# Mixing matrix worked out at the head of the second gather's stage, and the last relation table of each layer stored in four column groups

### Which function is being tuned?

```python
xn = _layernorm(x)
# relational graph layers, twice: a table of 8 relations per node, then a gather by edge
for l in range(2):
    W = einsum('rb,bio->rio', coeffs[l], bases[l])
    h = einsum('ni,rio->rno', x_l, W)               # the table: 3125 x 8 rows of 256
    msg = h[edge_type, src] * deg_inv[dst][:, None]
    x_l = segment_sum(msg, dst) + x_l @ self_loops[l]   # relu after l = 0
# linear attention on xn
dots = einsum('bhnd,bhne->bhde', k, v)              # summed over all nodes
out = einsum('bhnd,bhde->bhne', q, dots) / N
mixed = out @ w_out + b_out
x = x + x_l + mixed
```

### What was edited?

The call of `mix_pe` and `mix_dve` for the first block moves from the end of the second stage to the head of the third, ahead of VectorE's first masks there; with it goes VectorE's wait for the last store. The last tile's table is stored by `store_last_table`, which waits for each column group's copy by itself and sends the group in two transfers (112 and 13 rows of 512 columns), eight in all in place of two. In the first stage SyncE issues them, in the second ScalarE.

```diff
+        def store_last_table(e, l, stored, copied):
+
+            t = TILES - 1
+            dst = rows_of(t, rel_table[l], RELS)
+            e.wait_ge(stored, 32 * t + 64)
+            for c in range(4):
+                e.wait_ge(copied[c], t + (TILES * l + 2))
+                for a, b in zip(SPLIT, SPLIT[1:]):
+                    e.dma_start(dst[a:b, 512 * c:512 * (c + 1)], hst[a:b, t % 2, 512 * c:512 * (c + 1)]).then_inc(stored, 16)
...
-                with e.Fori(FIRST + UNROLL + 2, TILES) as t:
+                with e.Fori(FIRST + UNROLL + 2, TILES - 1) as t:
                     store_table(e, 0, t, s_hstored, s_hcopied, t)
+                store_last_table(e, 0, s_hstored, s_hcopied)
                 e.wait_ge(s_recs_out, 16)
                 e.wait_ge(s_wall_in, 256)
-                e.wait_ge(s_hstored, 32 * TILES + 64)
+                e.wait_ge(s_hstored, 32 * TILES + 160)
...
-                e.wait_ge(s_h1stored, 32 * TILES + 64)
+                e.wait_ge(s_h1stored, 32 * TILES + 160)
...
                 copy_groups(TILES - 1)
-                store_table(e, 1, TILES - 1, s_h1stored, s_hcopied, TILES - 1)
+                store_last_table(e, 1, s_h1stored, s_hcopied)
...
-                e.wait_ge(s_bw_in, 32)
-                mix_pe(e, 0, 3)
...
-                e.wait_ge(s_h1stored, 32 * TILES + 64)
-                mix_dve(e, 0, 3)
...
                 e.sem_inc(s_y, 1)
+                e.wait_ge(s_bw_in, 32)
+                mix_pe(e, 0, 3)
                 e.matmul(later_ps, zeros[0:1, 0:ROWS], zeros[0:1, 0:1].broadcast_to([1, TILES]), start=True, stop=False,
...
+                mix_dve(e, 0, 3)
                 build_onehots(e, g2, 0, ch)
                 split_biases(e, ch)
```

### Where does the old version spend its time?

One profiled execution on the slowest core, in us unless ns is written; L12 is line 12 of the kernel. 1 busy time (PEld: TensorE's weight loads), 2 busy tenths in 40 slices (PEclk: granted clock), 3 DMA queues, 4 the chain that ended last, 5 costly groups with the idle time before them and its releaser, 6 DMA issues. The chain is left out here.

```text
span 2338.5 us, 36481 instructions
## 1 busy us (share of the span) xinstructions
PE 1936.6 (83%) x9089; PEld 1448.7 (62%) x9090; DVE 1095.3 (47%) x3172; ACT 359.3 (15%) x875; POOL 1364.9 (58%) x1417
## 2 busy tenths in 40 slices
PE   2899869989998975888889897598898888769991
PEld 0444446667666654777777676465555776568981
DVE  5422245445444432554566567465553554431214
ACT  0211111111111100111111113111110000013330
POOL 0000077777777737777777772677777777425541
PEclk7899979999999997999999998799998898879996
DMA  9747444445444434333333333533333333412226
GB/s 221 201 138 235 144 125 142 148 154 154 136 151 143 139 116 134 102 102 100 104 102 102 101 102 107 188 104 101 104 104 98 119 104 110 140 33 67 70 67 189
DMA packets 124599, 292.39 MB, mean 125 GB/s; under 512 B 27938, under 2 KB 66140, under 8 KB 117585
## 3 DMA queue, kind: packets, MB, share of 16 engines
q0 software_dynamic: 65376, 178.61, 26.2%
q1 hardware_dynamic: 43770, 70.03, 10.4%
q10 hardware_dynamic: 15328, 42.27, 5.8%
HBM read 218.25 MB, written 72.55 MB: 124 GB/s over the span
## 5 line engine op out<-in xcount | busy, mean ns | idle before, releaser
L338 POOL DMA_INDIRECT whole<-rel_table,row_idx x832 | 825.5, 992 | 301.4 <-issue 246.8
L412 PE MATMUL bank<-whole 128*125 x2700 | 670.1, 407 | 153.7 <-SPq L346 132.4
L412 PEld LDWEIGHTS bank<-whole 128*125 128x125 f32 x2700 | 527.7, 200 | 276.8 <-issue 185.4
L338 POOL DMA_INDIRECT whole<-row_table,row_idx x416 | 413.3, 993 | 190.0 <-issue 120.5
L364 DVE TENSOR_TENSOR whole<-iota_t,dst_of 128x750 f32<-128x750 f32 x225 | 200.1, 938 | 87.5 <-PE bank L412 58.2
L706 PE MATMUL bank<-whole,xts 128*125 128x512 f32 x400 | 178.1, 598 | 5.6 <-POOL xts L583 5.6
L973 PE MATMUL bank<-split 128*125 128x512 f32 (+1 forms) x750 | 169.9, 383 | 1.0 <-DVE split L1019 1.0
L973 PEld LDWEIGHTS bank<-split 128*125 128x125 f32 x750 | 132.7, 186 | 39.6 <-issue 11.6
L1516 POOL DMA_INDIRECT side<-row,aux x58 | 56.1, 967 | 153.4 <-PE bank L1718 94.6
L583 POOL COPY xts<-xnt 128x250 f32 x25 | 9.7, 395 | 231.5 <-PE bank L706 156.9
L706 PEld LDWEIGHTS bank<-whole,xts 128*125 128x125 f32 x400 | 75.6, 190 | 94.2 <-issue 87.3
(11 more groups left out here) (318 smaller groups left out, 2235.8 us busy)
## 6 DMA issues: line engine op xcount, KB each, us to landing
rel_table<-hst SPq DMA_DIRECT2D x25, 896.0 KB
rel_table<-hst ACTq DMA_DIRECT2D x25, 896.0 KB
whole<-in_L_gnn_bases SPq DMA_DIRECT2D x64, 240.0 KB, 8.6
whole<-rel_table,row_idx POOLq DMA_INDIRECT x832
whole<-in_L_ffn_W SPq DMA_DIRECT2D x16, 512.0 KB, 8.1
whole<-row_table,row_idx POOLq DMA_INDIRECT x416
whole<-done ACTq DMA_DIRECT2D x5, 1120.0 KB
rel_w<-whole SPq DMA_DIRECT2D x64, 64.0 KB, 2.5
```

Source lines behind the costliest of these rows:

```text
L338: e.indirect_dma_start(ring[:, c % SLOTS, 0:DIM], None, g.table, bass.IndirectOffsetOnAxis(ap=row_idx[:, c:c + 1].bitcast(U32), axis=0))\
L412: mm = e.matmul(ps[0:ROWS, 0:g.width], hots[h][:, j, :], ring[:, ds(slot, 1), 0:g.width].rearrange("p a d -> p (a d)"), start=False, stop= ...
```

### How long did it take before?

| | |
|---|---|
| Time, median of 3 | 2340.61 us |
| Profiled execution, its own time | 2340.59 us |
| Its span | 2338.5 us |
| Granted TensorE clock, mean over the span | 0.922 |
| TensorE matmuls busy | 1936.6 us (83%) |
| GpSimd busy | 1364.9 us (58%) |
| VectorE busy | 1095.3 us (47%) |
| ScalarE busy | 359.3 us (15%) |

### Did it help?

New time over old: 0.9929, so faster.

| | before | after |
|---|---|---|
| Median, first comparison | 2340.24 us (4 runs) | 2324.10 us (4 runs, 2320.56 to 2326.76) |
| Median, second comparison | 2340.55 us (12 runs) | 2325.66 us (6 runs, 2319.44 to 2331.70) |
| Profiled span | 2338.5 us | 2320.7 us |
| Granted clock, mean | 0.922 | 0.926 |
| TensorE busy | 1936.6 us | 1931.1 us |

The ratio to before is 0.9929 (95% interval 0.9912 to 0.9946) in the first comparison and 0.9934 (0.9915 to 0.9953) in the second: faster by 0.7%, or 16.1 and 14.9 us by the medians. The prediction was 2327 us with a range of 2323 to 2333.

A forecast was written before the change was run, and what follows sets the result against it. At the two stage boundaries no engine bounds the kernel: GpSimd and TensorE wait for the last store and, at the second, the mixing matrix. Savings of 11.5 and 2 us make 13.5 of 2340.6: 2327 us, range 2323 to 2333.

The forecast's parts named there:

- The chain leaves the path whole: Second boundary: the 10.48 us mixing chain runs behind the boundary while the gather's first rows are fetched, costing nothing.
- Chain and masks end just inside the 13.2 us that the first rows need: Third stage's head: chain ends about 10.5 us after the gather's first issue, masks need some 2 more, within 13.19 us.
- The second store lands 1 us sooner: Second boundary: eight transfers end issuing at about 860.6 instead of 859.76, the last moving a quarter of the bytes; landing 1 us earlier.
- The worry that narrower rows are stored less well: Split stores of the last tables: quarter-width rows might be stored less well, losing part of the gain; no size given.
- the sum had 11.5: Second boundary: the chain off the path and the landing 1 us earlier, together 11.5 us saved.
- The first boundary saves 2 us: First boundary: three column groups go ahead of the last copy, cutting 2 us of the 6.1 us before the next stage.
- The gains add up, 13.5 us: Both boundaries: each stage behind them keeps its order and gather rate, so the savings total 13.5 us of 2340.6.
- The way to the other side: Second boundary: slowed chain outlasts the first landing by more than 12 us, TensorE's clock stays low longer; time about 2342 us.

### Why was the prediction right?

Main cause: the mixing matrix's chain, 10.5 us of VectorE and TensorE in turn, stood between the landing of the last relation table and the next stage's gather, and now runs behind that gather's first issue, while its first rows are fetched. The change made the kernel faster by 16.1 us in one comparison (2340.24 to 2324.10) and 14.9 us in another (2340.55 to 2325.66). The predicted time, 2327 us with a range of 2323 to 2333, held both. The gather of the third stage starts 4.7 us behind the last copy of the second in place of 16.9, and with the chain moved and the stores left as they were the kernel took 2328.6 us against 2340.9. An earlier start counts because GpSimd's issues carry that stage: 416 of them fill 541 of its 598 us, with hardly a wait but a pause of 0.30 us between two.

Point by point:

- **The chain leaves the path whole** (10.5 us of the sum). Right. With the move alone the gather started 10.45 us sooner behind the last copy. The chain itself did not get shorter (10.61 us in place of 10.48). With the chain ahead of the barrier, beside the store and in another buffer, it left the path only in part: the gather started 10.3 us behind the copy in both traces of that kernel, 5.5 us more than in the changed one.
- **Chain and masks end just inside the 13.2 us that the first rows need.** Missed by a little, and not the reason why the chain is hidden. The masks were put at some 2 us; from the end of the chain to the first sum it was 4.17 us (872.08 to 876.25). The first sum came 14.3 us behind the gather's first issue, and it was the masks that released it. It cost nothing: the first tile waits again for its later rows (6.0 us) and ended 32.3 us behind the first issue in place of 33.6. Nor does the stage hang on the first tile: from the gather's first to its last issue it took 541.2 and 542.7 us in two traces of the changed kernel and 537.6 with the chain alone moved, against 540.2 before.
- **With 10.5 us of further additions on VectorE ahead of the masks** the first tile ended 5.3 us later and the stage took 3.8 to 4.6 us longer. But those additions also held GpSimd: three of its issues took 3.2 to 3.5 us in place of 0.95, and the lengthening lies in the issues (546.6 us from first to last). How long a chain could stand there without touching GpSimd was not measured.
- **The second store lands 1 us sooner.** The mechanism was right, the size was off: it landed 3.65 us behind the last copy in place of 5.30, 1.65 us sooner, in the kernel with the grouped stores alone. The worry that narrower rows are stored less well did not come true. The whole boundary shrank by 12.2 us where the sum had 11.5.
- **The first boundary saves 2 us.** Measured 2.07 (6.12 to 4.05). The whole table's transfers landed 4.29 us behind the end of their issue (864.05 - 859.76, at the second boundary), the last column group's 2.28 us (863.19 - 860.91). The Trainium skill, "DMA: Bandwidth & Descriptors", section "Anatomy of one DMA — SWDGE (gpsimd) path", puts a transfer at a fixed part of about 2.0 us and a part that grows with the bytes at 436 GB/s; it was fitted to transfers issued by GpSimd, while these come from ScalarE. An estimate by it is 4.35 us for the table's 1.02 MB and 2.6 us for a group's 0.26 MB, each taken as one transfer though it goes in two. The trace is within 0.1 us of the first and 0.3 us below the second, so the two landings fit a fixed part that stays and a part that shrinks with the bytes left to send. No run varied the bytes alone.
- **The gains add up, 13.5 us.** The boundaries give 14.3 us in the traces (2.07 + 12.19). The two measured gains of 16.1 and 14.9 us have intervals of about 13 to 21 and 11 to 20 us (1 less the ratio's bounds, times before), so nothing beyond the boundaries is shown. In the first pair of traces the last stage was 5.6 us shorter, too, but the same kernel traced again had 865.7 us there in place of 860.6, near the 866.1 of before.
- **The stores alone.** They brought no difference that could be told from none (2339.2 against 2340.9 us, ratio 0.9973 to 1.0004). In that kernel's trace the second boundary did not shrink at all: the landing came 1.65 us sooner, but the chain behind it took 12.1 us in place of 10.5, with TensorE's granted clock at 0.70 in its second product in place of 1.00. Once the chain is off the path, the sooner landing counts: 6.4 us from copy to gather with whole stores, 4.7 with groups. The chain's length did not matter there: it took 12.7 us with the chain alone moved, and that stage was no longer for it (596.5 us to the next gather, against 596.7 before).
- **The way to the other side: the chain, slowed by transfers and gather, outlasts the first landing by more than 12 us.** It did not happen. Behind the barrier the chain took 10.6 us in the changed kernel, with a clock of 0.50 in its first eight products and 1.00 in the next sixteen, and GpSimd kept issuing every 1.25 us beside it.

What stays open: masks put 10.5 us later cost 8 to 10 us by the medians but 4 to 5 us in the trace of the stage, and whether the rest is more than the spread of the last stage was not tried.

### What carries over to other kernels?

A chain of small steps between two engines that stands alone in front of a barrier costs its whole length, here 10.5 us. Look for work behind the barrier that can start without its result, and check that the result is read only later. Then ask which engine carries the stage behind it. Here it was GpSimd with the gather's issues, so VectorE and TensorE could come late to their first tile, and an experiment that delays one engine must be checked for what it does to the engine that carries the stage. The last store in front of a barrier is worth splitting so that only a small piece is left to send when the last copy is done: the landing came 1.65 us sooner at one boundary and the next stage 2.07 us at the other.

### What did the runs show of the hardware?

- One and the same chain of 24 products took between 8.8 and 12.7 us, by the clock that TensorE was granted. After 1.13 us of idle time the first eight products took 1.97 us with the granted clock at 1.00 (2.4 GHz); behind an idle time of 4.4 to 6.7 us they took 3.63 to 3.75 us at 0.50 to 0.53 (1.2 GHz for all or nearly all of it). The next sixteen took 3.72 us at 1.00, and 5.13, 5.26 and 5.84 us at 0.72, 0.70 and 0.63. The Trainium skill, "TensorE: Matmul & The Clock Gate", section "Part 1: The HAM clock gate (the "warmup" mystery)", says that the throttled state is the default and that activity releases it; the first eight products agree, slow behind the long idle times and fast straight from work. Which of the later sixteen find the full clock differed from kernel to kernel.
- Work of VectorE can stretch GpSimd's issues of indirect transfers: beside three VectorE additions of two 125 x 3200 operands (3.49 us each) three issues took 3.53, 3.22 and 3.22 us, and 0.95 us before and behind them. Beside the chain's own copies, up to 1.29 us for a pair, they stayed at 0.94 to 0.95 us.
- Between executions whose instructions there are the same the last stage took 860.6 to 866.6 us. A single pair of traces can lend a change 5 us that it did not make.
- Eight transfers of the split table were issued in 3.4 us (0.42 each), and the last of them, 13 rows, landed 2.28 us behind its issue.
